# Gated cross-attention with routed experts on one core: four slot loads on another queue, tile norms shared differently, one pair of small factors issued earlier

## The edit

It has four parts. The loads of the slots at positions 4, 6, 8 and 10 are issued by ScalarE, between its copies of fold units and of the first slots, instead of by SyncE. In each group of four tiles ScalarE normalizes the even tiles and GpSimd the odd ones, where before ScalarE had the first two and GpSimd the last two; TensorE waits for one tile of each engine per pair, and ScalarE copies the first transposed pair before its second square root. VectorE computes the factors of row tile 0 (`residual_scale(0, 0)`) before the last piece of `prob_low` and not after it. TensorE does 20 dummy transposes at the start, not 24.

```diff
+        aside = turns[4:12:2]
@@ sync
-            for s in turns:
+            for s in [s for s in turns if s not in aside]:
                 row = nc.sync.value_load(slot_row[0:1, s:s + 1], min_val=0, max_val=EMPTY0)
                 sp.dma_start(srt[:, s, :], sorted_rows[bass.ds(row, P), :]).then_inc(slot_loaded[s], 16)
@@ gpsimd, norm_tiles
-                for i in range(XG * g + 2, XG * (g + 1)):
+                for i in range(XG * g + 1, XG * (g + 1), 2):
@@ scalar, norm_tiles
-                for i in range(XG * g, XG * g + 2):
+                for i in range(XG * g, XG * (g + 1), 2):
@@ scalar
             root(0)
             norm_tiles(0)
+            group_high(0)
             root(1)
-            group_high(0)
             group_high(1)
@@ scalar
             for n in range(3, NU - 3):
                 fold_hi_copy(n)
+            def load_aside(s):
+                row = nc.scalar.value_load(slot_row[0:1, s:s + 1], min_val=0, max_val=EMPTY0)
+                act.dma_start(srt[:, s, :], sorted_rows[bass.ds(row, P), :]).then_inc(slot_loaded[s], 16)
+
+            act.wait_ge(slot_row_ready, 2)
+            act.wait_ge(sorted_out, 16 * NT)
+            load_aside(aside[0])
             slot_norm(0)
             fold_hi_copy(NU - 3)
             slot_hi(0)
+            load_aside(aside[1])
             fold_hi_copy(NU - 2)
             slot_norm(2)
             slot_hi(1)
+            load_aside(aside[2])
             fold_hi_copy(NU - 1)
             slot_norm(4)
+            load_aside(aside[3])
             for n in range(2, NSL):
@@ vector
             residual(0, 0)
+            residual_scale(0, 0)
             prob_low(NF, REST, 0, slice(4 * P, T))
-            residual_scale(0, 0)
             residual(1, 1)
@@ tensor, transposes(n)
-                g = n // 2
-                if n % 2 == 0:
-                    pe.wait_ge(y_act, 2 * g + 2)
-                else:
-                    pe.wait_ge(y_pool, 2 * g + 2)
+                pe.wait_ge(y_act, n + 1)
+                pe.wait_ge(y_pool, n + 1)
@@ tensor
-            keep_warm(24)
+            keep_warm(20)
```

## The computation

```python
def attention(enc, dec):                       # enc 1601 x 256, dec 2048 x 256
    a = softmax(einsum('bed,btd->bet', enc, dec), axis=-1)
    return einsum('bet,bed->btd', a, enc)

def ffn(x, gate_w, gate_b, expert_w, expert_b, out_w, out_b):   # 8 experts, 256 -> 512 -> 256
    idx = argmax(x @ gate_w + gate_b, axis=-1)
    sel = the row of (x @ expert_w[idx] + expert_b[idx])
    return sel @ out_w + out_b

x = x + tanh(g_xattn) * attention(ctx, layernorm(x))
x = x + tanh(g_ffn) * ffn(layernorm(x), ...)
```

## Where the time went without the edit

| what | value |
|---|---|
| median of 3 runs | 214.84 us |
| the profiled execution, its own time | 215.45 us |
| its span | 213.3 us |
| TensorE (PE) busy | 196.4 us, 92% of the span |
| VectorE (DVE) busy | 164.0 us, 77% |
| ScalarE (ACT) busy | 117.9 us, 55% |
| GpSimd (POOL) busy | 141.4 us, 66% |
| mean granted TensorE clock | 0.994 |
| chain that ended last | PE 66%, DVE 14%, issue 5%, SyncE's queue 5%, DMA 4% |
| first exponential (L537): start, end of its sum | 23.88 us, 25.94 us |
| scores of context tile 2 (L1062): start on PE | 26.08 us |
| norm of two tiles on ACT (L508) | 1.09 us |
| transposes of group 4 (L1049): start on PE, wait before | 17.24 us, 1.14 us |
| indirect output transfer (L490): mean of 19, gap between two without a wait | 990 ns, 0.30 us |
| SyncE slot loads (L346): median from issue to landing | 2.4 us |
| first output transfer, last output transfer: start | 185.12 us, 209.18 us |

### Its profile

How to read it: one execution, slowest core, us unless ns; L and a number is a source line. 1 busy time by engine, 2 the same in 40 slices (tenths; PEclk the granted TensorE clock), 3 DMA queues, 4 the chain that set the end, 5 groups by cost and what they waited for, 6 DMA issues and landing times.

```text
span 213.3 us, 4977 instructions
## 1 busy us (share of the span) xinstructions
PE 196.4 (92%) x1522; PEld 141.9 (67%) x1522; DVE 164.0 (77%) x527; ACT 117.9 (55%) x186; POOL 141.4 (66%) x176
## 2 busy tenths in 40 slices
PE   0987999999999999998999999999999999999940
PEld 0955444444444445877879899999999889776730
DVE  0898599999999999776877776757667884768840
ACT  2369688888888888747135243333545334644400
POOL 2569979589877444904959788888788710276773
PEclk9999999999999999999999999999999999999997
DMA  5989999999100500010124132240413114366421
GB/s 161 370 249 344 308 277 278 256 274 267 52 0 7 189 0 0 3 62 0 30 73 126 46 130 68 83 123 25 123 50 121 57 53 124 105 192 180 145 93 40
DMA packets 24700, 27.11 MB, mean 127 GB/s; under 512 B 2644, under 2 KB 23080, under 8 KB 24682
## 3 DMA queue, kind: packets, MB, share of 16 engines
q1 hardware_dynamic: 22730, 22.40, 37.6%
q0 software_dynamic: 1680, 4.22, 5.4%
q10 hardware_dynamic: 272, 0.26, 0.5%
HBM read 12.65 MB, written 13.76 MB: 124 GB/s over the span
## 4 chain that ended last, share of the span: by engine, by line
PE 66%; DVE 14%; issue 5%; SPq 5%; DMA 4%; ACT 2%; POOL 1%; POOLq 1%; DVEq 0%; ACTq 0%
PE ps L1062 27%; PE ps L1175 23%; PE ps L1151 4%; PE ps L1315 3%; SPq L345 3%; DMA p_lo<-sorted_rows 2%; SPq L346 2%; DMA xr<-in_x_dram 2%; DVE stat L654 2%; PE ps L1094 2%; PE ps L1077 2%; PE ps L1185 2%; PE ps L1195 1%; PE ps L1289 1%; POOL out_dram L490 1%
## 5 line engine op out<-in xcount | busy, mean ns | idle before, releaser
L1175 PE MATMUL ps<-cT_hi,p_hi 128*128 128x256 f16 x208 | 56.0, 272 | 0.0
L1175 PE MATMUL ps<-cT_hi,p_lo 128*128 128x256 f16 x194 | 52.8, 272 | 0.0
L1175 PE MATMUL ps<-cT_lo,p_hi 128*128 128x256 f16 x194 | 52.8, 272 | 0.0
L394 POOL TENSOR_TENSOR p_lo<-prob,p_hi 128x1024 f16<-128x1024 f32 (+1 forms) x12 | 25.5, 2128 | 16.5 <-ACT p_hi L542 16.4
L469 POOL TENSOR_SCALAR stage<-stage 128x512 f32<-128x512 f32 x16 | 23.9, 1493 | 17.8 <-ACT prob L570 10.3
L537 ACT ACTIVATE prob<-ps,nbias 128x2048 f32<-128x2048 f32 (+1 forms) x13 | 25.6, 1967 | 11.6 <-DVE nbias L740 8.7
L490 POOL DMA_INDIRECT out_dram<-p_lo x19 | 18.8, 990 | 19.7 <-DVE p_lo L980 16.0
L737 DVE TENSOR_REDUCE smax<-ps 128x1 f32<-128x2048 f32 (+1 forms) x12 | 27.5, 2289 | 2.5 <-PE ps L1094 2.2
L757 DVE TENSOR_TENSOR p_lo<-prob,p_hi 128x1024 f16<-128x1024 f32 (+2 forms) x15 | 28.4, 1896 | 1.1 <-ACT p_hi L542 1.1
L542 ACT ACTIVATE p_hi<-prob 128x2048 f16<-128x2048 f32 (+1 forms) x13 | 24.8, 1909 | 0.4
L1062 PE MATMUL ps<-yT_hi,cT_hi 128*128 128x512 f16 (+1 forms) x88 | 22.6, 379 | 0.0
(11 more groups left out here) (183 smaller groups left out, 457.1 us busy)
## 6 DMA issues: line engine op xcount, KB each, us to landing
sorted_rows<-empty SPq DMA_DIRECT2D x4, 2201.5 KB, 22.9
stage<-in_L_ffn_expert_w_t_dram SPq DMA_DIRECT2D x8, 512.0 KB, 4.1
p_lo<-sorted_rows SPq DMA_DIRECT2D x19, 129.5 KB, 2.4
xr<-in_x_dram SPq DMA_DIRECT2D x3, 512.0 KB, 6.5
ctx<-in_ctx_dram SPq DMA_DIRECT2D x1, 1536.0 KB
stage<-in_ctx_t_dram SPq DMA_DIRECT2D x1, 768.0 KB, 8.8
stage<-in_ctx_t_dram SPq DMA_DIRECT2D x1, 577.0 KB, 9.5
xr<-in_x_dram SPq DMA_DIRECT2D x2, 256.0 KB, 4.3
```

The lines of the kernel that those rows point to most:

```text
L394: nc.gpsimd.tensor_tensor(p_lo[:, bass.ds(j, 1), POOL_T:T].rearrange("p a t -> p (a t)"), prob[:, b, POOL_T:T], p_hi[:, bass.ds(j, 1), POO ...
L1175: ins = nc.tensor.matmul(ps[:, C_BANKS[b], 0:D], left[0:right.shape[0], j, bass.ds(i * P, P)], right, start=j == 0 and m == 0, stop=j == N ...
```

## A guess before measuring

The prediction took TensorE to bound the first two changed places and GpSimd's output transfers the last. Its terms, -0.1 (start) + 0.5 (factors) + 0.25 us (loads), gave about 215.5 us, with a range of 214.4 to 216.9.

## Measured

The kernel now needs 0.81% more time.

The changed kernel takes 216.56 us (median of 6 runs, 216.43 to 216.81) against 214.85 us for the kernel before on the same chip (6 runs, 214.74 to 215.00). The ratio is 1.0081, with a 95% interval of 1.0068 to 1.0094: 1.7 us slower.

A forecast was written before the change was run, and what follows sets the result against it.

The forecast's parts named there:

- The factors: Middle, row tile 0: TensorE's 0.68 us wait goes, but VectorE idles for ScalarE's root and residual 1 moves; 0.5 us lost.
- One reading: Middle: TensorE has no other gap before the fold, beyond the logits' wait at 98.88 us; no size of its own.
- The loads: Slots: four loads moved from SyncE to ScalarE make the first output later and the output transfers faster; net 0.25 us lost.
- the delay: Slots: ScalarE's first load before slot 0's norm and three more before the last fold copy; first output about 1.1 us later.
- the credit: Output transfers: without waits for late loads, 18 steps take 23.22 us against 24.06, so 0.84 us can be won.
- strongest way to the other side: Slots: ScalarE issues loads in 0.84 us gaps between fold copies, first output not late, 0.84 us kept; 214.4 us.
- The start: First groups: tiles ready in pairs, TensorE leaves its 1.14 us wait about half a microsecond sooner; 0.1 us gained.

## Afterwards

### Why the kernel became slower, and where the prediction held and failed

**The main cause.** At three places the change put a step in front of one that another engine was about to need. The four slot loads on ScalarE stand on the way to the first output, and GpSimd's transfers follow the first at a fixed pace: alone, the loads cost 0.54 us (ratio 1.0025, 1.0012 to 1.0039). The factors of tile 0, moved ahead of a 1.7 us subtraction on VectorE, delay tile 1: alone 0.58 us (1.0027, 1.0010 to 1.0044). The copy of the first transposed pair, moved ahead of the second square root, delays VectorE's second factors and all that it does behind them: the edits of the start alone cost 0.30 us (1.0014, 0.9996 to 1.0032, an interval that just holds no change; the traces have 0.2 us). The three make 1.42 us of 1.7, and the rest is within their intervals.

**The factors: right, in mechanism and size.** The prediction had the 0.68 us wait of TensorE go and VectorE's chain of tile 1 come 0.5 us later, into a wait for the first logits that was there before. The traces show 0.55 us, with the wait grown from 0.17 to 1.62 us. It also said why the logits meet that chain: ScalarE normalizes tile 1 before it copies the transposes of tile 0. With the factors moved and those two swapped on ScalarE the kernel took 0.9973 of the time of the kernel before (0.9955 to 0.9991); the same move without the swap took 1.0027 (1.0010 to 1.0044). So the order on the next engine decided the sign of the move. The swap alone was not run, but before the change only 0.17 us of wait stood in front of the logits for it to win, and the traces have 0.33 us won from the first exponential to the first output with both, against 0.57 lost with the move alone. One reading was off without harm: TensorE was said to have no other gap before the fold, but it has one of 0.41 us, some 10 us later, which took up nothing of the delay.

**The loads: the delay right, the credit too large.** The prediction had the first output 1.1 us later, by the load in front of the norm of slot 0 and by three more loads that push the last fold copy; it came 0.97 us later, of which the three more loads were 0.05. Against this it set 0.84 us won, because the 19 output transfers took 24.06 us from first to last in the one trace at hand, and 18 steps of 1.29 us are 23.22. In five traces in which SyncE issued all loads the same stretch took 24.06, 24.06, 23.53, 23.31 and 23.29 us, and with the loads moved 23.26 to 23.32. Against the 23.22 the late loads cost 0.84 us in two of these executions, 0.3 in one and 0.1 in two, 0.4 us on the mean. That is the term that was mis-sized: 0.25 us lost was predicted for the loads, 0.54 measured. In the two traces with 24.06 us one load on the chain that ended last took 4.64 and 4.65 us to land, and VectorE's norm waited for it; the chain reaches this load through SyncE's issuing of the loads in front. In the three others the longest took 3.9 to 4.1 us, and no load is on that chain. Before the change, the load and the norm that waited (start us, length us):

```profile
187.79 4.64 DMA p_lo<-sorted_rows
...
192.46 0.41 DVE L957 TENSOR_SCALAR ctx<-p_lo 128x256 f32<-128x256 f32 x1 [0.98 <-DMA p_lo<-sorted_rows]
```

The executions' times fit this: with the loads alone moved 12 executions lie within 0.37 us (215.65 to 216.02), and the kernel before, beside them, within 1.43 us (214.63 to 216.06). With the same loads issued by ScalarE earlier, between fold copies, eleven of twelve lie within 0.37 us too, but the twelfth is 0.55 us over them (214.67 to 215.04, and 215.59). The kernel before was near its lowest beside the changed one (214.74 to 215.00), so there was probably little to win back just there; those executions have no trace that could show it. From lowest time to lowest time the three parts lose 1.02, 0.44 and 0.27 us, 1.73 together, and the whole change 1.69 (216.43 less 214.74). Single lowest times are weak evidence, but they put the loads first, at about 1 us.

The prediction's strongest way to the other side was ScalarE issuing in its idle gaps of 0.84 us. As the change places the loads this did not happen: the first one came between the last fold copy in front of slot 0 and the norm of slot 0, which had 0.15 us to spare, and TensorE idled 0.74 us. Placed behind three earlier fold copies and the third slot copy, the same loads won 0.47 us (0.9978, 0.9966 to 0.9991) and the first output was not late. The Trainium skill, in "DMA: Bandwidth & Descriptors", section "Issuing engines are not separate DMA queues", says that issuing from several engines saves only the issue time of the sequencer; the traces agree, as ScalarE's loads land no sooner: 2.2 us on the median against 2.3 for SyncE's in the changed kernel, and 3.5 against 2.6 with the loads in ScalarE's gaps. The Trainium skill's "Perfetto Trace Analysis", section "DMA Optimizations", says that spreading transfers over issuing engines may help where issuing is the limit; here it won 0.47 us at one place in ScalarE's list and lost 0.54 at another.

**The start: the wrong sign.** The prediction counted 0.1 us won, as TensorE, which it held to be the bound of this stage, could start some transposes earlier. TensorE's transposes did start half a microsecond earlier where the root stayed in front, and, as the prediction also said, ScalarE's four norms stood between them and any gain. But it passed over ScalarE's second square root, which the same diff puts behind a copy. The exponential that ends the stage hangs on VectorE's chain of statistics, factors and maxima, and this chain waits for the root: 16.65 us from the first factors to the first exponential after the change, 16.61 with the start alone, 16.40 with the root put back ahead of the copy, 16.39 before. That is 0.2 us lost in the traces; the times alone (1.0014, 0.9996 to 1.0032) don't settle the sign. Alternating the norms and dropping four dummy transposes brought nothing that could be measured (0.9995, 0.9978 to 1.0012).

**What stays open.** In the trace of the changed kernel the first factors start 0.25 us later than before, behind a load of x. In the six experiments' traces they start between 7.35 and 7.60 us, against 7.49 before and 7.74 after; whether that is chance was not tried. The alternating norms and the fewer dummy transposes were not timed apart, nor was ScalarE's new order without the factors moved, and it was not tried what all parts together give with the better places.

### What to carry to other kernels

A step moved ahead on one engine is paid by what it now stands in front of: follow that next step to the engine that waits for it, and look at that engine's own order, for the swap on ScalarE turned 0.58 us lost into 0.58 won (0.57 lost into 0.33 won by the traces). When spare issue work goes to another engine, put it into gaps that end well before the next step on the chain, and not next to the first output, from which a paced row starts. A stall read from one trace is one draw: the executions of the kernel before spread by 1.4 us, and those of the kernels with the loads moved by 0.4 to 0.9. Count the mean of such a stall, not what the one trace shows.

### What the runs showed of the hardware

The landing of 129.5 KB slot loads beside output transfers changes from one execution to the next: with the same program in that stretch the longest took 3.9 us in one trace and 4.65 in another, and from the first to the last output it took 23.29 to 24.06 us, 0.77 us apart. Issuing one such load held ScalarE's compute for 0.89 us between two of its instructions, of which the issue itself is 0.36. The read of the load's row number from on-chip memory took 0.47 us (the longest of four, their median is 0.28), but it started at 179.2 us and ran nearly all beside the copy in front (179.16 to 179.63). The fourth such load, issued at 185.26 beside the end of a norm, held ScalarE for only 0.20 us.
